# Two-layer graph network on 8 cores: the own mask leaves the gathered records and comes back as bits from a scratch, and the order of the work changes

## The edit

The 512 words of the own mask leave the gathered record, which holds x and the adjacency row only (`REC`). While it looks for reached nodes, ScalarE now writes the own columns scaled by 32768 and saturated into float8, so that an edge leaves a bit, and VectorE packs the bits of four nodes into one byte (`pack`, four operations of 128x128 words for each of seven blocks). The packed rows go to a scratch in DRAM (seven stores of 64 KB, on the queue of SyncE), and for each chunk GpSimd fetches 128 rows of 512 B from there by an indirect DMA of its own (`gather_edges`), which is issued in rounds 1 to 7 (`edges_of`); VectorE makes the mask from them by one shift-and-mask operation on 128x128 words (`chunk_mask`), ahead of the chunk's scores. The sum of x and bias moves from GpSimd to VectorE. ScalarE looks for reached nodes in all but one of the 128-row tiles that VectorE had. In the own phase the listing of all nodes stands ahead of the compare and the sums of the last own block. In round 2 TensorE does the own rows of scores inside the aggregation, VectorE the diagonals after both compares, and ScalarE the exponentials after both copies; some middle and last steps stand in another order, and the number of chunks is loaded later. At the end the check for large scores is made by ScalarE ahead of its part of the layer norm.

```diff
@@ -42,7 +42,7 @@
 HW = F + 1
-REC = OWN + F + N
+REC = F + N
 REC_FIRST = REC - N // 2
@@ -53,10 +53,15 @@
 ACT_REACH = 3
+EDGE = 32768.0
+EDGE_BIT = 3
+WORDS = OWN // 4
+ONE_EACH = 0x01010101
 XW_BANK, XW_BANKS = 2, 3
...
 CHAIN_AT = ((1, 3), (5, 7))
+ROWS_CHAIN_AT = ((4, 7),)
 OWN_CHAIN_AT = ((0, 1), (2, 3), (4, 5), (6, 7))
@@ -99,6 +104,11 @@
+def edges_of(r):
+    return {1: [0], 2: [1, 2], 3: [3, 4, 5], 4: [6, 7], 5: [8], 6: [9], 7: [10, 11]}.get(r, [])
 FIRST_SCORES = 3
@@ -126,6 +136,8 @@
+        edge_bits = nc.dram_tensor("edge_bits", (N // NB, WORDS), I32, kind="Internal").ap()
@@ -152,8 +164,18 @@
         a01t_tiles = a01t.rearrange("p s w -> p (s w)").bitcast(F8).rearrange("p (s q i b) -> p s q i b", s=2, q=NQ, b=NB)
-        mask = sb("mask", [P, NT, OWN], F8)
+        mask = sb("mask", [P, NT, OWN], I8)
+        mask_words = mask.rearrange("p t i -> p (t i)").bitcast(I32).rearrange("p (t w) -> p t w", w=WORDS)
+        edges = a01[:, 1].rearrange("p (s b i) -> p s b i", s=2, b=NB)
+        edge_words = a01[:, 1].bitcast(I32).rearrange("p (s b w) -> p s b w", s=2, b=NB)
+        edge_rows = sb("edge_rows", [P, LEAST, WORDS], I32)
+        edge_index = sb("edge_index", [P, NK], U32)
+        edge_bit = sb("edge_bit", [P, NK], I32)
+        valid_byte = sb("valid_byte", [P, NK], I32)
+        valid_half = sb("valid_half", [P, NK], I32)
+        valid_words = sb("valid_words", [P, NK], I32)
         whs = sb("whs", [P, NT, HW], F32)
+        packed = whs[:, OT + LEAST:OT + LEAST + NQ - 1, 0:WORDS].bitcast(I32)
         f_all = sb("f_all", [P, OT + NT], F32)
@@ -175,6 +197,8 @@
         f_top = sb("f_top", [1, 1], F32)
+        f_over = sb("f_over", [1, P], I8)
+        f_limit = sb("f_limit", [1, 1], F32)
         is_wide = sb("is_wide", [1, 1], I32)
@@ -262,6 +284,9 @@
         end_landed = sem("end_landed")
+        edges_landed = [sem(f"edges_landed{i}") for i in range(LEAST)]
+        packed_part, packed_ready, edges_stored, edge_index_ready, valid_step = (
+            sem("packed_part"), sem("packed_ready"), sem("edges_stored"), sem("edge_index_ready"), sem("valid_step"))
         filled, consts, ones_ready, norm_consts = sem("filled"), sem("consts"), sem("ones_ready"), sem("norm_consts")
@@ -315,7 +340,7 @@
-        def rounds(eng, engine, round_of, finish, wide_or_not, wide_pass, before):
+        def rounds(eng, engine, round_of, finish, wide_or_not, wide_pass, before, counted_at=0):
@@ -348,8 +373,10 @@
                 before()
-                n = chunk_count(eng)
+                n = None
                 for k in range(LEAST):
+                    if k == counted_at:
+                        n = chunk_count(eng)
                     round_of(k, NK, n)
@@ -391,10 +418,12 @@
                         sp.wait_ge(own01_ready, i - IN_SLOTS + 1)
-                        sp.wait_ge(reach_ready, (i - IN_SLOTS + 1) * ACT_REACH)
-                        sp.wait_ge(reach_end_ready, i - IN_SLOTS + 1)
+                        sp.wait_ge(reach_ready, (i - IN_SLOTS + 1) * NB)
                     sp.dma_start(own_in[:, i % IN_SLOTS].rearrange("p b i -> p (b i)"), own_t[q]).then_inc(
                         own_landed[i % IN_SLOTS], 16)
+                for i, q in enumerate(OWN_ORDER[:-1]):
+                    sp.wait_ge(packed_ready, i + 1)
+                    sp.dma_start(edge_bits[q * P:(q + 1) * P, :], packed[:, i]).then_inc(edges_stored, 16)
@@ -442,7 +471,6 @@
                     pool.wait_ge(binned, pieces_before(k - REC_SLOTS + 1))
-                    pool.wait_ge(mask_ready, k - REC_SLOTS + 1)
                     pool.wait_ge(xb_ready, k - REC_SLOTS + 1)
@@ -460,6 +488,20 @@
                         rest_landed[s], 16)
+                if k >= LEAST:
+                    gather_edges(k)
+            def gather_edges(k):
+                if k == 0:
+                    pool.wait_ge(edges_stored, 16 * (NQ - 1))
+                    pool.wait_ge(edge_index_ready, 1)
+                if k >= LEAST:
+                    pool.wait_ge(mask_ready, k - LEAST + 1)
+                column = place(k)
+                where = bass.IndirectOffsetOnAxis(ap=edge_index[:, column:column + 1], axis=0)
+                pool.indirect_dma_start(edge_rows[:, k % LEAST], None, edge_bits[:, :], where, bounds_check=N // NB - 1,
+                                        oob_is_err=False).then_inc(edges_landed[k % LEAST], 16)
@@ -495,12 +537,9 @@
             def round_of(r, count, n):
-                if r < count:
-                    pool.wait_ge(rec_landed[r % REC_SLOTS], 16 * (r // REC_SLOTS + 1))
-                    if r >= 2:
-                        pool.wait_ge(y_ready, OT + r - 1)
-                    nc.gpsimd.tensor_tensor(xb[:, r % 2], rec_in(r)[:, OWN:OWN + F].bitcast(F32), b_rows[:],
-                                            ALU.add).then_inc(xb_ready, 1)
+                if 2 <= r <= AHEAD:
+                    for c in edges_of(r):
+                        gather_edges(c)
                 for c in there(sums_of(r), count):
@@ -508,6 +547,9 @@
                         gather(r + AHEAD)
+                if r < 2 or r > AHEAD:
+                    for c in edges_of(r):
+                        gather_edges(c)
@@ -537,11 +579,15 @@
                 act.wait_ge(own_landed[i % IN_SLOTS], 16 * (i // IN_SLOTS + 1))
-                if i > 0:
-                    act.wait_ge(reach_ready, i * ACT_REACH)
-                for b in range(ACT_REACH):
-                    nc.scalar.activation(junk[:, b], own_in[:, i % IN_SLOTS, b], ACT.Relu,
+                if i >= 2:
+                    act.wait_ge(packed_ready, i - 1)
+                for b in range(ACT_REACH if i == NQ - 2 else NB):
+                    nc.scalar.activation(edges[:, i % 2, b].bitcast(F8), own_in[:, i % IN_SLOTS, b], ACT.Relu, scale=EDGE, saturate=False,
                                          accum_out=reach[:, (q - 1) * NB + b:(q - 1) * NB + b + 1]).then_inc(reach_ready, 1)
+                if i == NQ - 2:
+                    nc.scalar.activation(edges[:, i % 2, ACT_REACH].bitcast(F8), own_in[:, i % IN_SLOTS, ACT_REACH], ACT.Relu,
+                                         scale=EDGE, saturate=False).then_inc(reach_ready, 1)
@@ -596,8 +642,6 @@
                 for half, copied in enumerate((copied_first, copied_last)):
-                    if half == 1 and k == FIRST_SCORES - 1:
-                        own_exponentials()
                     if half == 1 and k == LAST - 1:
@@ -647,6 +691,8 @@
                     front(r)
+                if r == FIRST_SCORES - 1:
+                    own_exponentials()
                 for c in there(chains_of(r), count):
@@ -679,6 +725,12 @@
                 nc.scalar.preload_act_table(ACT.Sqrt)
+                if done == 0:
+                    act.wait_ge(far_turned, 1)
+                    nc.scalar.activation(f_over[:], f_far_ps, ACT.Relu, bias=f_limit[:], accum_out=f_top[:]).then_inc(
+                        top_ready, 1)
+                    act.wait_ge(top_ready, 1)
+                    nc.scalar.activation(is_wide[:], f_top[:], ACT.Sign).then_inc(wide_known, 1)
                 scale_end(done)
@@ -763,19 +815,19 @@
                     project_group(q)
+                number_slots(0, EARLY_GROUPS * NB)
                 own_group(0)
-                number_slots(0, EARLY_GROUPS * NB)
                 for q in (5, 6):
                     project_group(q)
+                list_nodes(0, EARLY_GROUPS * NB, EARLY)
                 own_group(1)
-                list_nodes(0, EARLY_GROUPS * NB, EARLY)
                 project_group(7)
...
                 number_slots(1, NK)
-                for i in range(NQ - 2, NQ):
-                    own_group(i)
+                own_group(NQ - 2)
                 list_nodes(1, NK, NK)
+                own_group(NQ - 1)
@@ -825,7 +877,7 @@
-                chains = list(zip(chains_of(k), OWN_CHAIN_AT if k == 1 else CHAIN_AT))
+                chains = list(zip(chains_of(k), OWN_CHAIN_AT if k == 1 else ROWS_CHAIN_AT if k == FIRST_SCORES - 1 else CHAIN_AT))
                 if k >= 2:
@@ -834,6 +886,8 @@
                     sum_groups(k, [q])
+                    if k == FIRST_SCORES - 1 and q == 2:
+                        own_rows()
                     for c, (turn_at, project_at) in chains:
@@ -910,8 +964,6 @@
                     turn(r, range(NQ // 2), 0)
-                    if r == FIRST_SCORES - 1:
-                        own_rows()
                     for c in own_tiles(r):
@@ -920,12 +972,15 @@
                     for c in there(chains_of(r), count):
-                        if len(attended) > 1:
+                        apart = len(attended) > 1
+                        if apart:
+                            attend(attended.pop(0), first, last)
+                        chain_turn(c)
+                        if apart:
                             attend(attended[0], first, last, range(ATT))
-                        chain_turn(c)
```

(84 more changed lines are left out.)

## The computation

```python
# x: (4096, 128) f32; adj: (4096, 4096) int32, symmetric, with its diagonal, about 5 entries a row
def _L0_gnn_ref(x, adj, W, b):
    a = (adj == 1).astype(x.dtype)
    deg = jnp.sum(a, axis=1, keepdims=True)
    agg = jnp.einsum('ij,jf->if', a, x) / deg
    return agg @ W.T + b

def _L1_gnn_ref(h, adj, W, a):
    Wh = h @ W
    a1, a2 = (a[:F_OUT, 0], a[F_OUT:, 0])
    f1 = Wh @ a1
    f2 = Wh @ a2
    e = jax.nn.leaky_relu(f1[:, None] + f2[None, :], negative_slope=ALPHA)   # ALPHA = 0.2
    e = jnp.where(adj > 0, e, NEG_INF)
    attention = jax.nn.softmax(e, axis=1)
    h_prime = attention @ Wh
    return jax.nn.elu(h_prime)

x = _layernorm(x + _L0_gnn_ref(x, adj, L0_gnn_W, L0_gnn_b), axis=-1)
x = _layernorm(x + _L1_gnn_ref(x, adj, L1_gnn_W, L1_gnn_a), axis=-1)
```

## The kernel as it stood

| what | value |
| --- | --- |
| time, median of 3 runs | 149.79 us (148.8 to 149.89) |
| profiled execution | 149.43 us; span of the slowest core 147.7 us, of the others from 144.4 |
| busy on that core | PE 112.6 us, DVE 116.0, ACT 69.4, POOL 61.0 |
| DMA | 6213 packets, 39.37 MB, mean 267 GB/s |
| DMA share of 16 engines, 20 to 116 us | 0.98 to 1.01 in stretches of 6 or 10 us, but 0.89 in 76 to 86 |
| PE busy, 86 to 106 us | 20.00 of 20 us |
| PE busy, 46 to 66 us | 14.4 of 20 us |
| PE's wait for the diagonals (L1177), ahead of L900 | 1.8 us, once |
| tail: `f_top` and `is_wide` on DVE (L1315, L1317) | 144.31 to 144.68 us |

### Its profile

How to read it: one execution, slowest core, us unless ns; L and a number is a source line. 1 busy time by engine, 2 the same in 40 slices (tenths; PEclk the granted TensorE clock), 3 DMA queues, 4 the chain that set the end, 5 groups by cost and what they waited for, 6 DMA issues and landing times.

```text
span 147.7 us, 2721 instructions; the slowest of 8 cores (144.4 to 147.7 us)
## 1 busy us (share of the span) xinstructions
PE 112.6 (76%) x905; PEld 98.2 (67%) x905; DVE 116.0 (79%) x288; ACT 69.4 (47%) x187; POOL 61.0 (41%) x67
## 2 busy tenths in 40 slices
PE   0094289897495597959995999999998799998600
PEld 0094189885384486638874999999886698887500
DVE  0767897978896999969539999867689769967891
ACT  3000773698591113563275372744644353664451
POOL 0300000405800888786804888866694040511000
PEclk9999559999999689995999999999999999999965
DMA  3899989999999999999999699999999995000002
GB/s 53 270 323 331 258 191 331 332 364 339 348 310 348 319 392 265 329 320 339 338 377 339 245 350 267 324 295 324 350 343 334 329 358 223 33 4 0 0 0 71
DMA packets 6213, 39.37 MB, mean 267 GB/s; under 512 B 820, under 2 KB 1460, under 8 KB 2356
## 3 DMA queue, kind: packets, MB, share of 16 engines
q0 software_dynamic: 3600, 27.85, 56.1%
q1 hardware_dynamic: 2160, 10.82, 22.7%
q10 hardware_dynamic: 432, 0.46, 1.8%
HBM read 40.11 MB, written 0.26 MB: 273 GB/s over the span
## 4 chain that ended last, share of the span: by engine, by line
DMA 30%; PE 28%; DVE 20%; issue 7%; ACT 6%; POOL 3%; SPq 3%; DVEq 0%; POOLq 0%; ACTq 0%
DMA arena<-own_t 16%; DMA arena<-rec_rest,index 14%; PE ps L820 12%; PE ps L888 4%; PE ps L812 4%; DVE a L1199 2%; PE ps L715 2%; PE ps L797 2%; POOL arena L450 2%; DVE a L1188 2%; DVE weights L1085 2%; SPq L388 2%; DVE own L1034 2%; PE ps L900 1%; PE ps L726 1%
## 5 line engine op out<-in xcount | busy, mean ns | idle before, releaser
L820 PE MATMUL ps<-xparts,a01t 128*128 128x257 f16 x384 | 49.6, 277 | 0.7 <-ACT a01t L606 0.3
L820 PEld LDWEIGHTS ps<-xparts,a01t 128*128 128x128 fp8e5 x384 | 37.8, 99 | 6.9 <-issue 0.9
L470 POOL TENSOR_TENSOR rstd<-vare,minus_half 128x1 f32<-128x1 f32 x16 | 18.3, 1194 | 30.8 <-DVE vare L1161 30.8
L606 ACT ACTIVATE a01t<-ps 128x512 f32<-128x512 f32 x22 | 13.1, 598 | 29.7 <-PE ps L812 29.5
L812 PE MATMUL ps<-ident,a 128*128 128x128 f32 x96 | 15.9, 294 | 7.4 <-DVE a L1188 4.8
L543 ACT ACTIVATE a<-arena 128x512 int8<-128x512 int32 x21 | 13.0, 619 | 16.5 <-DMA arena<-own_t 16.5
L715 PE MATMUL ps<-w0t_sb,arena 128*128 128x128 f32 x64 | 11.9, 364 | 9.7 <-DMA arena<-xt 7.1
L812 PEld LDWEIGHTS ps<-ident,a 128*128 128x128 f32 x96 | 11.8, 150 | 9.2 <-DVE a L1188 5.5
L715 PEld LDWEIGHTS ps<-w0t_sb,arena 128*128 128x128 f32 x64 | 11.2, 273 | 10.0 <-issue 7.0
L726 PE MATMUL ps<-xparts,own 128*128 128x257 f16 x128 | 15.4, 274 | 0.8 <-DVE own L1034 0.8
L726 PEld LDWEIGHTS ps<-xparts,own 128*128 128x128 fp8e5 x128 | 12.2, 98 | 3.2 <-DVE own L1034 1.4
(11 more groups left out here) (139 smaller groups left out, 199.4 us busy)
## 6 DMA issues: line engine op xcount, KB each, us to landing
arena<-own_t SPq DMA_DIRECT2D x8, 1024.0 KB, 16.4
arena<-xt SPq DMA_DIRECT2D x4, 512.0 KB, 8.0
x_own_sb<-x_own ACTq DMA_DIRECT2D x1, 256.0 KB, 14.8
w_all_sb<-w_all SPq DMA_DIRECT2D x1, 129.0 KB, 8.2
out<-arena SPq DMA_DIRECT2D x1, 128.0 KB, 1.8
out<-arena ACTq DMA_DIRECT2D x1, 128.0 KB, 2.0
arena<-rec_first,index POOLq DMA_INDIRECT x6, 16.9
arena<-rec_rest,index POOLq DMA_INDIRECT x6, 17.9
```

The costliest lines, as they stand in the source:

```text
L470: nc.gpsimd.tensor_tensor(rstd[:, at:at + 1], vare[:, at:at + 1], minus_half[:, 0:1], ALU.pow).then_inc(rstd_ready, 1)
L606: nc.scalar.activation(a01t[:, k % 2, half * N // 8:(half + 1) * N // 8].bitcast(F32), ps[:, 2 + half, :], ACT.Copy).then_inc(copied, 1)
L820: mm = nc.tensor.matmul(ps[:, 4 + k % 2, 0:XW], a01t_tiles[:, k % 2, q, :, b], xparts[:, q * NB + b, :], start=(q == 0 and b == 0), stop=( ...
```

## Forecast, written ahead of the run

The rounds were taken as bound by both the DMA engines and TensorE. 149.8 - 2.0 (start) - 1.8 (diagonals) - 0.3 (end), and 0 to 1 from DMA, gave 145.5 us, range 141.5 to 150.0.

## Measured

Faster: a run takes 1.2% less time than it did.

| | before | after |
| --- | --- | --- |
| time, median | 150.09 us (12 runs) | 147.91 us (12 runs, 147.35 to 148.98) |
| ratio | | 0.9884, 95% interval 0.9856 to 0.9913 |
| profiled execution, spans of the cores | 144.4 to 147.7 us, mean 145.9 | 144.3 to 145.8 us, mean 145.1 |
| last flag step of the own phase (L1048; L1140), mean of the cores | 40.2 us | 42.9 us |
| first compare of a record (L1188; L1282), mean of the cores | 48.0 us | 50.5 us |

The kernel got faster by 1.2%, about 1.7 us, where 4.3 us were forecast. Some executions of every kernel here run a few per cent longer with one die behind the other, and the ratios and the means over several runs leave them out. The rounds start 2.5 us later than before, where they were to start 2.0 us earlier, and from their start to the end the kernel needs 3.3 us less.

The account below looks back on a forecast made before the run.

Parts of the forecast that it names:

- The start of the rounds: Own phase: listing ahead of the last own block, less net VectorE work, was to leave about 2 us of start won.
- the listing of the nodes hide behind the 12.74 us transfer: Own phase: most of the last two VectorE operations, running to 45.6 us, could hide behind the transfer ending at 40.9 us.
- 8.4 us of packing less 4.0 us of reductions: VectorE: gains 28 bit operations at an estimated 0.3 us each, 8.4 us, and loses six reductions of 0.67 us, 4.0 us.
- The bytes, less the added packets: DMA: 3.15 MB fewer record bytes, 9.4 us of all engines, against added packets; 2 us won at best, nothing or loss at worst.
- The small packets: DMA: 896 stored and 1536 fetched packets of 512 B, an estimated 50 to 75 ns each, 7.6 to 11.4 us.
- The 98 ns a packet: DMA: time the small-packet queue took for a packet of 1.07 KB, from which the 512 B estimate was made.
- the engine that gets rid of an addition: Rounds: a 0.35 us addition moves from GpSimd to VectorE.
- The wait of 1.8 us for the diagonals: TensorE: its 1.8 us wait for the diagonals goes, as other sums run ahead of it.
- 0.3 us of the end: End of the kernel: the check for large scores leaves it, about 0.3 us.
- A round on VectorE stays as it was: Rounds: the 0.5 us mask becomes a quarter-size one, and a 0.35 us addition comes from GpSimd.
- The rival of the prediction: Small packets cost 14.9 us against 9.4, edge rows queue before records, packing delays 2 us: 152 us; slower had 0.13.

## Afterwards

### Why the prediction was right in its direction and too high in its gain

The kernel became faster, as forecast, by 1.2% (ratio 0.9884, interval 0.9856 to 0.9913) and not by 2.9%. Main cause, as measured: the own mask's 512 words less in each gathered record buy much (with the words gathered again but unread the kernel took 2.9 to 4.0% more than the changed one, 4 to 6 us), but most of it is paid back at two places, to the packing of the bits on VectorE in the own phase (with three of the four packing operations left out, 1.4% or 2.1 us less than the changed kernel) and to the twelve fetches of edge rows (with eleven left out, 2.1% or 3.2 us less). These figures come from different kernels and chips and are not meant to add up. What the move of the sum of x and bias to VectorE is worth by itself, no run shows.

**The start of the rounds was to come 2.0 us earlier; it came 2.5 us later (50.5 against 48.0 us).** This is the step that failed: it is off by 4.5 us, more than the whole miss of 2.6 us. The prediction let the listing of the nodes hide behind the 12.74 us transfer of the last own block. Its own terms did not give 2 us: from 40.9 to 45.6 us there are 4.7 us, the 1.2 us compare of the block among them, and 8.4 us of packing less 4.0 us of reductions are 4.4 us against it, which leaves 0.3 us. And the listing is VectorE's work, so only idle time of VectorE can hide it. Three stretches of the kernel before (third busy time is VectorE's, behind PE and PEld):

```profile
20.00:30.00 10.00, 9.63 (x82) 9.05 (x82) 8.85 (x25) 6.30 (x19) 1.67 (x1) 0.90 0.99 306
30.00:40.00 10.00, 7.50 (x64) 5.84 (x62) 8.46 (x13) 8.29 (x25) 4.49 (x4) 1.00 1.01 350
40.00:46.00 6.00, 5.48 (x55) 4.52 (x56) 5.23 (x17) 3.82 (x2) 0.80 (x1) 1.00 0.98 325
```

Idle in them were 26 - (8.85 + 8.46 + 5.23) = 3.5 us, and the change adds 8.8 us of packing and takes 4.0 us of reductions away, 4.8 us more. The costs were forecast well (8.4 us), their place was not: the engine fills up, and the last flag step slips from 40.2 to 42.9 us. With 21 of the 28 packing operations left out it came at 39.9 us and the first compare at 46.6 us. The listing ahead of the last own block, alone in the kernel before, moved the first compare by 0.6 us and gave no gain (ratio 1.0103, 1.0053 to 1.0152): the flags are ready (40.2 us) at about the time the block has landed (40.9 us), and VectorE had waited 0.7 us for it, so there was hardly a wait to hide the listing in.

**The bytes, less the added packets, were to be worth 0 to 1 us; the DMA time won was about 3 us.** The words' share was sized nearly right: 9.4 us of all engines were counted out, and with the words gathered again the record queue took 8.1 us more of all engines (1382 and 1252 engine-us, that is, microseconds of one of the 16 engines, on the mean of the cores). The small packets were sized too high, at 7.6 to 11.4 us. The stores added 23 to 26 engine-us for 1008 packets (slowest cores, means of the cores), 23 to 26 ns each. The fetches are 384 packets in the trace and not 1536: the record queue took 56 engine-us more with the twelve than with none of them (the kernel with the fetches on SyncE), and 27 more than with one. Stores and fetches together are 3 to 5 us of all engines. The 98 ns a packet that the forecast stood on was that of one core: in the same trace the queue of the small packets took 43 engine-us on that core and 23 to 26 on the other seven, 53 to 61 ns a packet. Of the words' 8.1 us of DMA time 4 to 6 reached the time of the kernel.

**GpSimd stood in the sum only as the engine that gets rid of an addition.** Twelve indirect DMAs at 1.5 us, 18.2 us of issue between 70 and 117 us, were not charged. GpSimd's waits for variances fell from 12.3 to 1.9 us between 56 and 116 us, that is, it became full, and the DMA engines went idle for a fifth of 76 to 96 us because the next records' gathers were issued late. The Trainium skill, page "GPSIMD Engine Reference", section 4, says that a DMA issued through this engine has its descriptors written by GpSimd's own cores; the trace agrees in that a fetch of 64 KB kept GpSimd busy for 1516 ns. That the fetches hold the kernel up was shown by leaving eleven out (3.2 us less, DMA share back from 0.79 and 0.76 to 0.98 and 0.99). With the twelve transfers issued by SyncE instead the DMA share was back as well, but the time stayed at 0.990 of the kernel before: five cores ended at 142.4 to 144.7 us, but three with full DMA engines at 145.2 to 148.0, and the slowest counts. Against the kernel before on the same chip, the five other cores gained 2.7 us so (3.4 with one fetch) and the three late ones 1.7 us (5.0 with one fetch). So the issue on GpSimd holds up the five. For the three that were late before the change already, DMA time is what is left as the limit; how much of it is the fetches' own is open, as the plain transfers of SyncE took 65 engine-us where the fetches took 27 to 56. Why just these three have less room on DMA the runs do not show.

**The wait of 1.8 us for the diagonals and 0.3 us of the end** were to add to 2.1 us. The wait is gone from TensorE's list of waits. In the kernel before, these orders alone gave 0.9%, 1.3 us (0.24% to 1.54%): on the mean over the runs five cores won about 2 us, and the three late ones, which set the time, about 1 us. The end was mis-sized: from its first reciprocal to the end of the span it takes 9.2 to 9.3 us on every core before and 8.4 to 8.6 us after, and 8.4 us with these orders alone, so it gave 0.8 us and not 0.3.

**A round on VectorE stays as it was** nearly held: the mask from the fetched words takes 339 ns and the addition 282 ns, 0.62 us together, where the old mask took 0.48 to 0.55.

**The rival of the prediction**, 152 us by small packets, a clogged queue and 2 us of packing, had the delay by the packing right (2.5 us late) and the packets wrong (stores and fetches 3 to 5 us of all engines and not 14.9).

That the rest of the kernel came out near its forecast is in part luck: from the first compare to the end it was to need 2.3 us less and needed 3.3, but with bytes worth more than counted and GpSimd's issues, 3.2 us with the transfers, not counted at all.

### What to carry over

Work hides only in the idle time of the engine that does it: before a step is moved behind a transfer, count that engine's idle microseconds in the stretch against what the change adds to it. Where bytes are cut by a lookup, charge the lookup to three accounts, the engine that prepares it, the engine that issues each fetch, and the DMA queue. Where DMA and TensorE are both nearly full, removed bytes can be worth a good part of their DMA time: here 4 to 6 us of 8.1. And take the price of a packet from all cores of the trace: the one core read here had nearly twice that of the others.

### What the runs showed of the hardware

- An indirect DMA of 128 rows of 512 B took GpSimd 1516 ns on the mean (1000 to 2169), no less than the parts of the records with 8 KB and more a row in the same kernel (group means of 1062 to 1478 ns): with 128 rows each, the issue did not grow with the bytes of a row.
- An indirect fetch of 128 rows of 512 B has 32 packets in the trace (384 more on the record queue for twelve), the same 64 KB as a plain DMA of SyncE 144. The twelve took 27 to 56 engine-us as indirect fetches, from the record queue with one and with none of them, and 65 as plain ones (means of the cores). A store's packet took 23 to 26 ns of an engine. Beside them stand 248 and 368 ns for packets of 5 and 7.7 KB on the mean (q1 and q0 before).
- An operation of VectorE on three 128x128 int32 operands took 347 ns, close to the 352 ns of an f32 one with three, and one on two of them 215 ns.
- With the edge rows brought by SyncE, cores of the same program had a full TensorE or waited for DMA in the same stretch (106 to 116 us: 10.00 and 6.99 of 10 us busy). So the mean of the cores' spans fell by 2.3 us against the kernel before on the same chip (146.9 to 144.6 us), and the time only by 1.0% or 1.5 us.
